# The value-bias row four output tiles earlier, and six residual tiles loaded ahead

**Profile.** The page is one execution under the profiler, slowest core; times in us unless marked ns, Lnnn a source line. Parts: engine busy times, 40 slices in busy tenths (PEclk is TensorE's granted clock), DMA queues, the critical chain, the costliest instruction groups (busy, mean ns, idle before and its releaser), DMA issues.

```text
span 1329.8 us, 22035 instructions; the slowest of 8 cores (1324.0 to 1329.8 us)
## 1 busy us (share of the span) xinstructions
PE 1305.1 (98%) x6270; PEld 595.6 (45%) x6270; DVE 1034.0 (78%) x1673; ACT 813.4 (61%) x1303; POOL 572.0 (43%) x430
## 2 busy tenths in 40 slices
PE   7999999999999799999999999999999999999998
PEld 3544454444444344444444444444444444444443
DVE  7376755633268799988988898898898889889884
ACT  6336624625156887676676667667667666666760
POOL 4734777466056101444344443444434434433430
PEclk9999999999999899999999999999999999999999
DMA  9995579699988893200310220130031022002003
GB/s 281 174 230 178 165 219 297 215 266 240 129 232 309 147 165 79 72 24 17 88 56 17 57 72 17 36 107 17 17 92 53 17 57 72 21 29 78 19 17 111
DMA packets 85578, 149.13 MB, mean 112 GB/s; under 512 B 40740, under 2 KB 41036, under 8 KB 85460
## 3 DMA queue, kind: packets, MB, share of 16 engines
q1 hardware_dynamic: 78244, 121.51, 30.6%
q0 software_dynamic: 6912, 25.17, 12.0%
q10 hardware_dynamic: 304, 1.06, 0.6%
HBM read 122.52 MB, written 41.97 MB: 124 GB/s over the span
## 4 chain that ended last, share of the span: by engine, by line
PE 90%; DVE 3%; DMA 3%; issue 2%; ACT 2%; POOL 0%; ACTq 0%; SPq 0%; DVEq 0%; POOLq 0%
PE pf L675 32%; PE pf L705 17%; PE pf L688 16%; PE pf L389 5%; PE pf L564 5%; PE pf L428 4%; PE pf L454 3%; PE pf L506 3%; PE pf L548 2%; PE pf L527 1%; DVE mx L857 1%; DMA x1scr<-xo 1%; DMA z2scr<-z2b 1%; DMA rbscr<-rbb 1%; DVE bn L924 0%
## 5 line engine op out<-in xcount | busy, mean ns | idle before, releaser
L1495 POOL TENSOR_TENSOR gb<-gb,ga 128x512 f32<-128x512 f32 x224 | 321.0, 1433 | 476.4 <-ACT gb L1247 476.4
L1052 DVE SCALAR_TENSOR_TENSOR rbits<-ga,gb 128x512 int32<-128x512 f32 x256 | 288.9, 1129 | 0.3
L1237 ACT ACTIVATE kb<-pf,b1x 128x512 int32<-128x512 f32 x256 | 174.9, 683 | 175.9 <-PE pf L675 175.1
L688 PE MATMUL pf<-w2a,yt 128*128 128x512 bf16 x1024 | 257.4, 380 | 9.1 <-ACT yt L1255 9.0
L705 PE MATMUL pf<-w2b,yt 128*128 128x512 bf16 x1024 | 252.6, 379 | 0.1
L675 PE MATMUL pf<-z2cmA,w 128*128 128x512 bf16 x1024 | 242.1, 381 | 0.0
L675 PE MATMUL pf<-z2cmB,w 128*128 128x512 bf16 x1024 | 241.9, 379 | 0.0
L1047 DVE SCALAR_TENSOR_TENSOR gb<-rbits,gb 128x512 f32<-128x512 int32 x256 | 225.3, 880 | 0.0
L1246 ACT ACTIVATE ga<-kb 128x512 f32<-128x512 int32 x256 | 159.7, 624 | 84.4 <-DVE rbits L1052 82.9
L1247 ACT ACTIVATE gb<-kb,c 128x512 f32<-128x512 int32 x256 | 181.5, 709 | 0.0
L1029 DVE TENSOR_SCALAR rbits<-kb 128x512 int32<-128x512 int32 x256 | 114.4, 447 | 79.5 <-ACT kb L1237 77.5
(11 more groups left out here) (112 smaller groups left out, 1090.5 us busy)
## 6 DMA issues: line engine op xcount, KB each, us to landing
ring<-xs SPq DMA_DIRECT2D x48, 512.0 KB, 6.7
ring<-xt_h SPq DMA_DIRECT2D x32, 512.0 KB, 14.0
x1scr<-xo SPq DMA_DIRECT2D x32, 512.0 KB, 4.1
xh<-x1scr SPq DMA_DIRECT2D x64, 256.0 KB, 2.8
ys<-xh SPq DMA_DIRECT2D x64, 256.0 KB, 2.1
z2scr<-z2b SPq DMA_DIRECT2D x32, 256.0 KB, 2.9
w<-w_h POOLq DMA_DIRECT2D x16, 512.0 KB, 15.5
xin<-xs SPq DMA_DIRECT2D x14, 512.0 KB, 13.9
```

The lines of the kernel that those rows point to most:

```text
L688: mm = t.matmul(bank(tt), y_tile(c, ft, tt), w2[0][:, ft, :], start=(ft == 0), stop=(ft == 31))
L1052: v.scalar_tensor_tensor(out=rbits[n % 5][:], in0=ga[n % 3][:], scalar=256.0, in1=gb[n % 3][:], op0=ALU.mult, op1=ALU.add).then_inc(S["v_h ...
L1237: a.activation(out=kb[n % 3][:], in_=bank(h_bank(n)), func=AF.Identity, bias=b1x[:, n % 32:n % 32 + 1], scale=256.0).then_inc(S["a_k"], 1)
L1495: g_.tensor_tensor(out=gb[n % 3][:], in0=gb[n % 3][:], in1=ga[n % 3][:], op=ALU.subtract).then_inc(S["g_d"], 1)
```

**Starting point.**

| what | us |
|---|---|
| median of three runs | 1330.91 |
| lowest and highest run | 1328.82, 1580.45 |
| the profiled execution: its time | 1331.53 |
| its span (slowest core; fastest core) | 1329.8 (1324.0) |
| TensorE busy | 1305.1 (98%) |
| VectorE, ScalarE, GpSimd busy | 1034.0, 813.4, 572.0 |

**Task.**

```python
h   = ln(ln(x)) * norm_w + norm_b            # first residual is ln(x) + x, below
q, k, v = split(h @ qkv_w.T + qkv_b)         # 2048 tokens x 1024 channels each
w   = softmax(q.T @ (k / sqrt(2048)))        # 1024 x 1024: channels attend to channels
a   = (w @ v.T).T @ proj_w.T + proj_b
x1  = x + (a + ln(x))
z2  = ln(x1)
hid = fix(pwl_gelu(fix(z2 @ w1 + b1)))       # fix: round to multiples of 1/256
out = x1 + fix(hid @ w2 + b2)
```

**Modification.** In the second sequence alone, the extra slot moves from the ninth place to the fifth, behind the first four tiles; the tiles behind it take the freed places, and the eviction and the store and read-back of the row move with it. When the row has been read back, SyncE loads the x of output tiles 8 to 13 into six buffers of their own, in the space of the projection weights and of the softmax result. Those six tiles drop out of the ring.

```diff
+RB_SLOT = [8, 4]
+EARLY_X = range(8, 14)
...
-              + [("T", 1, k) for k in range(16)] + [("O", 1, m) for m in range(16)])
+              + [("T", 1, k) for k in range(16)] + [("O", 1, m) for m in (*range(8), 14, 15)])
...
+def n_slot(b, i):
+    return i if i < RB_SLOT[b] else i + 2
...
+        px = [sb(f"px{i}", [128, 1024], F32, OFF_P + 4096 * i) for i in range(6)]
...
# out_stores
-                    last = min(UNIT["O", b, min(m + 1, 15)] + 6, UNIT["O", b, 15])
+                    last = UNIT["O", 0, min(m + 1, 15)] + 6 if b == 0 else UNIT["O", 1, 6] + m
+                    last = min(last, UNIT["O", b, 15])
...
             load_z2cm(0, range(4, 8))
+            s.wait_ge(S["d_rbb"], 32)
+            for m in EARLY_X:
+                s.dma_start(out=px[m - 8][:], in_=x_tile(16 + m)).then_inc(d_px[(m - 8) // 3], 16)
             out_stores(1)
...
# n_stage
-                    if s == 9:
+                    if s == RB_SLOT[b] + 1:
                         continue
...
-                    if s == 8:
+                    if s == RB_SLOT[b]:
                         t.wait_ge(S["v_bvr"], 8)
...
# residual
+                if b == 1 and m in EARLY_X:
+                    a.wait_ge(d_px[(m - 8) // 3], 48)
+                    src = px[m - 8]
+                else:
+                    u = UNIT["O", b, m]
+                    landed(a, u)
+                    src = ring[u % 6]
...
# ScalarE's program
                 n_evict(1, i)
-                if i == 8:
+                if i == 4:
                     store_row(1)
-                elif i == 12:
+                elif i == 6:
                     spread_row(1)
```

More of the change, by code:

```diff
@@ L231, in build_program @@
         d_z2cm = [E(nc.semaphore(f"d_z2cm{i}")) for i in range(2)]
+        d_px = [E(nc.semaphore(f"d_px{i}")) for i in range(2)]
         d_xh = [E(nc.semaphore(f"d_xh{i}")) for i in range(NX)]
@@ L510, in wait_n_slot @@
             def wait_n_slot(b, s):
-                if s == 8:
+                if s == RB_SLOT[b]:
                     t.wait_ge(S["v_rb"], b + 1)
                 else:
-                    j = s if s < 8 else s - 2
+                    j = s if s < RB_SLOT[b] else s - 2
                     t.wait_ge(S["v_n"] if j % 2 else S["a_n"], 8 * b + j // 2 + 1)
@@ L531, in n_stage @@
                 for s in range(4, 18):
-                    if s == 9:
+                    if s == RB_SLOT[b] + 1:
                         continue
-                    if s >= 8:
-                        wait_n_slot(b, 1 if s == 17 else s - 8)
+                    if s >= 8 and s != RB_SLOT[b] + 9:
+                        wait_n_slot(b, s - 8)
+                    elif s >= 8:
+                        wait_n_slot(b, 1 if b == 0 else 4)
                     bk = ring_banks[s % 8]
-                    if s == 8:
+                    if s == RB_SLOT[b]:
                         t.wait_ge(S["v_bvr"], 8)
@@ L544, in n_stage @@
                     else:
-                        i = s if s < 8 else s - 2
+                        i = s if s < RB_SLOT[b] else s - 2
                         d, h = i // 2, i % 2
@@ L888, in n_evict @@
             def n_evict(b, i):
-                s = i if i < 8 else i + 2
+                s = n_slot(b, i)
                 v.wait_ge(S["pe_n"], 16 * b + i + 1)
@@ L899, in rb_evict @@
                 v.wait_ge(S["pe_rb"], b + 1)
-                o = 512 * XB[b][0]
+                o = 512 * (XB[b] + YB[b])[RB_SLOT[b] % 8]
                 v.tensor_tensor(out=rbb[:, 0:256], in0=pf[:, o:o + 256], in1=rbb[:, 256:512],
@@ L1010, in vector_program @@
                 m_evict(1, 2 * i + 1)
[L1011 to L1017, removed]
+            n_evict(1, 1)
+            n_evict(1, 3)
+            rb_evict(1)
+            for i in range(5, 16, 2):
+                n_evict(1, i)
             v.tensor_scalar(out=b1x[:], in0=b1c, scalar1=256.0, scalar2=None, op0=ALU.mult).then_inc(S["v_set"], 1)
@@ L1202, in residual @@
                 g = 16 * b + m
-                u = UNIT["O", b, m]
-                landed(a, u)
+                if b == 1 and m in EARLY_X:
[5 more added lines that the diff above has]
+                    src = ring[u % 6]
                 if m == 0:
@@ L1211, in residual @@
                     a.wait_ge(S["a_z2"], g - 3)
-                a.activation(out=xo[g % 4][:], in_=ring[u % 6][:], func=AF.Identity, bias=A2[:, g:g + 1],
+                a.activation(out=xo[g % 4][:], in_=src[:], func=AF.Identity, bias=A2[:, g:g + 1],
                              scale=A1[:, g:g + 1]).then_inc(S["a_tl"], 1)
```

**After the run.** Run time stayed within half a per cent, up by 0.26%.

The kernel with the change took 1334.03 us (median of 23 runs; the kernel before took 1330.13 us over 23 runs beside it). The ratio is 1.0026, 95% interval 1.0020 to 1.0033: slower by about 3.5 us. Some executions run in a slower state, with a lower granted clock on one die and up to a fifth more time; ratios and means here are taken from the others.

The account below looks back on a forecast made before the run. The prediction took TensorE as the limit where the change acts. From 1330.91 us it subtracted 1.85 us (at most 1.3 us of TensorE's waits plus 0.55 us of VectorE's lag), giving about 1329.1 us, between 1326.5 and 1331.3 us.

Parts of the forecast that it names:

- The step that failed: Second output stage: six early loads take 3 MB out of the stage where stores and loads share the DMA engines.
- near 367 us: Second sequence's row: leaving four tiles earlier, about 7 us on TensorE, it is back before the first residual can be ready.
- strongest rival: Six loads queue ahead of first x1 stores; residuals 4 to 7 wait, TensorE stalls some 3 us, 1333 us; no chance given.
- The term held constant: Feed-forward part: TensorE's 8.6 us wait for the first w2 load stays, since that load shifts with the last stores.
- GpSimd's first addition: Second output stage: it waits for the residual alone, no longer for the row, and starts some 1.4 us sooner.
- the forecast 1.85 us: Whole predicted gain on the path that sets the end: at most 1.3 us of TensorE's waits plus 0.55 us of VectorE's lag.
- The 1.3 us: Second output stage: TensorE's waits for VectorE's x1 tiles, counted as gained at most.
- The 0.55 us: End of second output stage: VectorE's lag, from TensorE done at 428.95 us to last x1 tile's start at 429.50 us, counted as gained.
- x1 stores did land sooner, as forecast: Second output stage: with early loads out of the shared traffic, x1 stores land sooner and ScalarE's 10.7 us wait shrinks.

**Why the prediction was wrong.**

**The main cause.** The six early loads, 3 MB, put more bytes beside the first x1 stores than the DMA engines could move in time. The early loads without the moved row made the kernel slower by the same ratio as the whole change, 1.0026; the moved row without the loads gave 1.0001; three early loads in place of six gave 0.9996. On the slowest core of the changed kernel's trace the first x1 store took 11.64 us instead of under 5.72 us. There are four x1 buffers, so the fifth residual waited for that store, its x1 tile came late, and TensorE stood 2.87 us behind the sixth output tile. The wait and the lower granted clock after it (0.66 in 395 to 400 us) made its output stage 59.97 us long, where a core without the wait took 55.25 us: of the 4.72 us more, 2.87 us are the wait and about 1.85 us came behind it.

**The step that failed.** The prediction said that the early loads "take 3 MB of the traffic out of the stage in which stores and loads share the DMA engines". On four of the eight cores they did not leave it. They were issued at 364.58 to 372.20 us, the output stage began at about 371 us, and the first x1 stores are issued from 376 us on. The time at which the row would be back, which gates the loads, was put near 367 us by shifting the old 6.00 us read-back. On four cores that came out: the loads began at 364.58 to 368.62 us. On the other four the read-back had moved into a stretch where the DMA engines were full (1.28 on the slowest core, where it took 11.96 us); and SyncE itself was there issuing transposed loads until 371.22 us, so it would not have come sooner for an earlier row. On these four the engines were still busy in 371 to 377 us with packets of under 512 bytes, 1418 to 1789 of them, which I take to be the transposed loads', and moved 173 to 224 GB/s, where the others moved 324 to 415.

**The range was too narrow on that side.** The prediction named the right mechanism as its strongest rival (the loads in front of the first x1 stores, TensorE standing some 3 us, 1333 us) and then ended its range at 1331.3 us. The wait was 2.0 to 2.9 us on three cores, as that sentence had it; the time was 1334.03 us. That the two lie so close is partly luck: the lower clock after the wait was not in that sum, and nor was what the next paragraph tells.

**The term held constant.** The prediction let the 8.6 us for which TensorE waits in the feed-forward part stay, as the first w2 load would shift with the last stores. The load did shift: the w2 loads began at 440.90 us instead of 439.36 us on the slowest cores. But the first product came 9.65 us after that instead of 13.76 us, and the wait was 3.61 us. Over the cores it ran from 1.1 to 8.6 us before and from 0.8 to 3.6 us with the change. So in the two traces the changed kernel is not the slower one (1330.77 and 1331.53 us), although its output stage is 2.34 us longer on the slowest core. A late core also gets some of its delay back: in 460 to 500 us TensorE waits 1.9 us for ScalarE on core 6 and 6.2 us on core 5, which had no wait in the output stage. How much of such a wait reaches the end in a typical run is not shown.

**The row's share.** That GpSimd's first addition would wait for the residual instead of the row came true: in the changed kernel it waits for ScalarE alone and starts at 373.03 us, 1.1 us sooner. It gained nothing that can be measured (with the row moved and no early loads the ratio was 1.0001, 0.9991 to 1.0011, while the forecast 1.85 us would be 0.9986). The 1.3 us that TensorE waited on the slowest core of the kernel before were not the row's: with the row alone moved it waited 1.7 us on the worst core, while ScalarE stood 9.6 us for x1 stores. The 0.55 us by which VectorE's last x1 tile lagged behind TensorE became 0.18 us, at the end of a stage that ended 2.45 us later.

**The loads' share.** On the four cores that came to the loads by 368.62 us, x1 stores did land sooner, as forecast: ScalarE waited 2.1 to 5.1 us for them, where it waited 8.9 to 10.7 us on every core before. TensorE did not wait at all there, and its output stage took 55.25 us, beside 57.63 us on the slowest core before; but three cores of the kernel before had no such wait either. And the time is that of the slowest of eight cores. Over the runs, six loads alone raised the mean of the cores by only 1.8 us (1325.4 to 1327.2 us) and the slowest by 3.4 us (1328.3 to 1331.7 us). I had read one core and left out that the cores differ by several us in when SyncE gets through its transposed loads.

**Order or bytes.** Putting the loads behind the stores does not help: with one early load behind each of the first six x1 stores, on another chip, every core waited 2.4 to 6.6 us and the ratio was 1.0041. That it is the bytes beside the stores fits all runs, but is argued from the number of loads and not shown by itself. Six buffers of their own and a shorter ring are not the cause: with the same ones and the loads issued at 342 us by ScalarE, no core waited over 0.4 us for an x1 tile. The loads had no free place there, though: TensorE stood up to 10.0 us for ScalarE's evictions, which waited for the row's small stores behind the loads (up to 25.72 us), and the ratio was 1.0063.

**What stays open.** Whether six loads that land wholly before the first x1 store would gain anything. With four transposed loads replaced by plain ones they began early enough, no core waited, and the ratio was 1.0000, but TensorE's granted clock of 0.81 in that stage left the stores more time. That the early start is what spares a core is otherwise read from cores side by side: with the change, none of the four that began before 369 us waited, and three of the four after 371 us did.

**What to carry to other kernels.**

Loading ahead moves bytes, it does not remove them: look at the DMA engines' busy share in the stretch that the loads move to, and at what will be issued behind them. Where the wait is gated by an engine's queue, price the queue on every core, since the slowest core sets the time and the cores differ in when they get there. A transfer on the critical path should not be priced by its old duration when it moves into a busy stretch: here the read-back's 6.00 us became 11.96 us on the slowest cores, and 3.7 to 6.8 us became 4.5 to 12.2 us over all. And a wait read from one core is not a constant: look at it on all eight before a sum keeps it.

**What the runs showed of the hardware.**

- Four row stores of 1 KB each, which took 5.69 us on one core, took 25.72 us behind 3 MB of loads from the same engine. Without such loads they took up to 15.97 us, and with them 15.63 us on one core, so the loads are not the whole of it.
- A full busy share does not say how much the DMA engines move: in 371 to 377 us they moved 173 GB/s at 1.14 on core 6, with 1789 of 1935 packets under 512 bytes, and 412 GB/s at 1.03 on core 5, with 74 of 676.
- On core 6 the DMA engines moved 402 GB/s at a busy share of 1.00 in 384 to 388 us. The Trainium skill, DMA: Bandwidth & Descriptors, section "Where 436 GB/s comes from", gives about 358 GB/s as the memory's limit for a core, half of 716 GB/s for two cores; core 6 alone was above that half here, while cores 6 and 7 together moved 686 GB/s in that stretch of their traces.
- The granted clock fell behind a wait of 2.87 us (0.66 over 395 to 400 us on core 6), and also behind waits of 2.04 and 2.66 us on two other cores (0.76 over 393 to 400 us).
